# Prefixes scanned by pairs of links, and the small passes over the links moved to GpSimd

## What was changed

Each row of grid parts is now laid out as 65 pairs: two slots with a reset value (+2^60, -2^60) and then the 128 links. VectorE's scan goes over pairs: each step adds both members of a pair to the running sum, and the result lands in the slot of the pair's odd link. The resets take the place of the multiplication by `keep`. The prefixes of the even links are made by GpSimd, as prefix of the pair before plus the value. All negations (h's were on ScalarE) and x's byte pass (it was on ScalarE) are on GpSimd.

```diff
 RESET = 2.0 ** 60
 CHAIN = 3 * P
+PAIRS = P // 2 + 1
+LEAD = 6
+PITCH = LEAD * PAIRS
+LINKS = LEAD + OWN * PITCH
 ROUND_BIAS = 1.5 * 2.0 ** 23
 QMAX = 32767.0
 
@@ -165,9 +169,9 @@
...
-        keep = sb("keep", [P, OWN // 2, P])
-        links = [shared["x_links"][:, :].rearrange("p (n a) -> p n a", a=CHAIN), sb("h_links", [P, OWN, CHAIN])]
+        link_tiles = [shared["x_links"], sb("h_links", [P, LINKS])]
+        links = [tile[:, LEAD:LINKS].rearrange("p (n a) -> p n a", a=PITCH)[:, :, 0:CHAIN] for tile in link_tiles]
...
+        def pair_sums(c):
+
+            return link_tiles[c][:, 0:OWN * PITCH].rearrange("p (s a) -> p s a", a=LEAD)[:, :, LEAD - 2]
+
+        def grid_values(c):
+            return grid_part[c][:, :, 2:2 * PAIRS]
+
+        def even_prefixes(engine, c, i):
+
+            rows = row_parts(PARTS)[i]
+            before = pair_sums(c).rearrange("p (n m) -> p n m", m=PAIRS)[:, rows, 0:P // 2]
+            even = prefix_slots(c)[:, rows, :].rearrange("p n (m e) -> p n m e", e=2)[:, :, :, 0]
+            value = grid_values(c)[:, rows, :].rearrange("p n (m e) -> p n m e", e=2)[:, :, :, 0]
+            return engine.tensor_tensor(even, before, value, ALU.add)
...
+            for c in (X, H):
+                for e, value in enumerate((RESET, -RESET)):
+                    nc.gpsimd.memset(grid_part[c][:, :, e:e + 1], value).then_inc(resets_set, 1)
...
+            def make_x_odd(u, i):
+
+                pool.wait_ge(low_copied[X], G * u + PAIR * (i + 1))
+                rows, late_links = row_parts(PARTS)[i], slice(P // 2, P)
+                nc.gpsimd.tensor_scalar(x_last_bytes(I8)[:, rows, late_links], x_last_bytes(U8)[:, rows, late_links],
+                                        -128.0, 1.0, ALU.mult, ALU.mult).then_inc(x_made_odd, 1)
+
+            def even_values(c, u, i):
+
+                pool.wait_ge(odd_prefixes[c], PARTS * u + i + 1)
+                even_prefixes(nc.gpsimd, c, i).then_inc(prefix_ready[c], 1)
...
             for t in range(EXACT):
-                negate(X, t, 0)
+                for i in range(PARTS):
+                    make_x_odd(t, i)
+                    even_values(X, t, i)
+                    negate(X, t, i)
+                for i in range(PARTS):
+                    even_values(H, t, i)
+                    negate(H, t, i)
                 if t == 0:
                     pool.wait_ge(x_ready, 4)
-                pool.wait_ge(prefix_ready[H], PARTS * (t + 1))
-                negate(X, t, 1)
-                if t == 0:
                     x_diagonal(1)
...
-            def make_x_odd(u, i):
-
-                act.wait_ge(low_copied[X], G * u + PAIR * (i + 1))
-                rows, late_links = row_parts(PARTS)[i], slice(P // 2, P)
-                nc.scalar.activation(x_last_bytes(I8)[:, rows, late_links], x_last_bytes(U8)[:, rows, late_links],
-                                     ACT.Copy, scale=-128.0).then_inc(x_made_odd, 1)
-
-            def negate(c, u, i):
-
-                act.wait_ge(prefix_ready[c], PARTS * u + i + 1)
-                rows = row_parts(PARTS)[i]
-                nc.scalar.mul(minus_slots(c)[:, rows, 0:P - 1], prefix_slots(c)[:, rows, 0:P - 1], -1.0) \
-                    .then_inc(negated[c], 1)
...
-                v.tensor_tensor_scan(links[c][:, rows, :].rearrange("p n (k a) -> p (n k) a", a=3)[:, :, 1],
-                                     keep[:, :, :].rearrange("p n k -> p (n k)"),
-                                     grid_part[c][:, rows, :].rearrange("p n k -> p (n k)"),
-                                     0.0, ALU.mult, ALU.add).then_inc(prefix_ready[c], 1)
+                pairs = grid_part[c][:, rows, :].rearrange("p n (m e) -> p (n m) e", e=2)
+                v.tensor_tensor_scan(pair_sums(c)[:, rows.start * PAIRS:rows.stop * PAIRS], pairs[:, :, 0],
+                                     pairs[:, :, 1], 0.0, ALU.add, ALU.add).then_inc(odd_prefixes[c], 1)
```

More of the change, by code:

```diff
@@ L167, in exact_and_plain @@
         diag = [[sb(f"x_diag{i}", [P, G, OWN, K], F32R) for i in range(2)], [sb("h_diag", [P, G, OWN, K], F32R)]]
-        grid_part = [sb("x_grid_part", [P, OWN, P]), sb("h_grid_part", [P, OWN, P])]
-        keep = sb("keep", [P, OWN // 2, P])
-        links = [shared["x_links"][:, :].rearrange("p (n a) -> p n a", a=CHAIN), sb("h_links", [P, OWN, CHAIN])]
+        grid_part = [sb(f"{k}_grid_part", [P, OWN, 2 * PAIRS]) for k in ("x", "h")]
+        link_tiles = [shared["x_links"], sb("h_links", [P, LINKS])]
+        links = [tile[:, LEAD:LINKS].rearrange("p (n a) -> p n a", a=PITCH)[:, :, 0:CHAIN] for tile in link_tiles]
         sums = [sb("x_sums", [P, OWN]), sb("h_sums", [P, OWN])]
@@ L218, in exact_and_plain @@
         low_copied = [sem("x_low_copied"), sem("h_low_copied")]
+        odd_prefixes = [sem("x_odd_prefixes"), sem("h_odd_prefixes")]
         prefix_ready = [sem("x_prefix_ready"), sem("h_prefix_ready")]
@@ L232, in exact_and_plain @@
         early_sigmoids, early_magnitudes = sem("early_sigmoids"), sem("early_magnitudes")
-        zeroed, bias_zeroed, biases_ready, keep_set = (sem(n) for n in (
-            "zeroed", "bias_zeroed", "biases_ready", "keep_set"))
-        units_set, ones_set, keep_ready = sem("units_set"), sem("ones_set"), sem("keep_ready")
+        zeroed, bias_zeroed, biases_ready, resets_set = (sem(n) for n in (
+            "zeroed", "bias_zeroed", "biases_ready", "resets_set"))
+        units_set, ones_set = sem("units_set"), sem("ones_set")
         ZEROS = (4, 7)
@@ L246, in x_last_bytes @@
         def x_last_bytes(dt):
-            return links[X][:, :, :].bitcast(dt).rearrange("p n (k a) -> p n k a", a=12)[:, :, :, 0]
+            rows = link_tiles[X][:, :].bitcast(dt)[:, 4 * LEAD:4 * LINKS].rearrange("p (n a) -> p n a", a=4 * PITCH)
+            return rows[:, :, 0:4 * CHAIN].rearrange("p n (k a) -> p n k a", a=12)[:, :, :, 0]
         def prefix_slots(c):
@@ L522, in copy_grid @@
                     act.wait_ge(prefix_ready[c], PARTS * (u - 1) + g // PAIR + 1)
-                nc.scalar.mul(bank_slots(grid_part[c], g), groups(bank), -1.0).then_inc(grid_copied[c], 1)
+                nc.scalar.mul(bank_slots(grid_values(c), g), groups(bank), -1.0).then_inc(grid_copied[c], 1)
             def copy_low(c, bank, g, u):
@@ L643, in _ @@
                                    unit[:, 0:1].broadcast_to([P, G * P])).then_inc(zeroed, 1)
[L644 to L648, removed]
             for part in (x_grid, x_low):
@@ L651, in _ @@
                     part(0, g)
-            make_x_odd(0, 0)
             act.wait_ge(loaded, 32)
@@ L672, in _ @@
                         copy_low(H, h_prod[:, g, :], g, t)
-                    negate(H, t, i)
                 if t == 0:
-                    make_x_odd(0, 1)
                     fold_x(0, OWN // 2, OWN)
@@ L691, in _ @@
                             (x_low if part else x_grid)(t + 1, g)
-                    if more_x and part and half == HALVES[0]:
-                        make_x_odd(t + 1, 0)
                 for slot in range(slot + 1, SLOTS_PER_STEP):
                     side_work(t, slot)
-                if more_x:
-                    make_x_odd(t + 1, 1)
                 if t == EXACT - 1:
@@ L1030, in _ @@
                     weight_parts(H)
-                    dve.wait_ge(keep_ready, 1)
+                    dve.wait_ge(resets_set, 4)
                     prefix_sums(X, 0, 0)
@@ L1361, in build_program @@
         shared = {k: ctx.enter_context(nc.sbuf_tensor(k, s, F32)) for k, s in shapes.items()}
-        shared["x_links"] = ctx.enter_context(nc.sbuf_tensor("x_links", [P, OWN * CHAIN], F32))
+        shared["x_links"] = ctx.enter_context(nc.sbuf_tensor("x_links", [P, LINKS], F32))
         shared["gate_abs"] = ctx.enter_context(nc.sbuf_tensor("gate_abs0", [P, T * P], I16))[:, :]
```

## What the kernel has to compute

```python
def step(prev_h, xw_t):                       # recurrence over 32 time steps
    next_h = jnp.tanh(xw_t + prev_h @ Wh)     # xw = x @ Wx + b
    return (next_h, next_h)
...
x = act_qdq(hs)                               # 16 bit fake quantisation by the peak of all tokens
up = act_qdq(x @ lpbq_dequant(w_up).T)
gate = act_qdq(x @ lpbq_dequant(w_gate).T)
sig = fixed_qdq_u16(jax.nn.sigmoid(gate))
gate = act_qdq(gate * sig)
o = act_qdq(gate * up)
return x_in + o @ lpbq_dequant(w_down).T
```

## The kernel as it stood

| what | value |
|---|---|
| median of 3 runs | 466.63 us (465.78 to 466.76) |
| span of the profiled execution, slowest core | 463.3 us |
| spans of the 8 cores | 458.1 to 463.3 us |
| VectorE busy | 424.7 us, 92% |
| ScalarE busy | 384.8 us, 83% |
| TensorE busy | 320.4 us, 69% |
| GpSimd busy | 75.3 us, 16% |
| four scans of a step, 44 in all | 99.3 us |
| sums of h on VectorE (`fold_h`), 22 | 72.5 us, 3,337 ns each |
| sums of x on ScalarE (`fold_x`), 156 | 80.1 us, and 35.2 us of reading the sums |
| last exact step's bias addition starts at | 381.0 us |

### One profiled run, no edit

How to read it: one execution, slowest core, us unless ns; L and a number is a source line. 1 busy time by engine, 2 the same in 40 slices (tenths; PEclk the granted TensorE clock), 3 DMA queues, 4 the chain that set the end, 5 groups by cost and what they waited for, 6 DMA issues and landing times. The chain is left out here.

```text
span 463.3 us, 4553 instructions; the slowest of 8 cores (458.1 to 463.3 us)
## 1 busy us (share of the span) xinstructions
PE 320.4 (69%) x1417; PEld 232.6 (50%) x1417; DVE 424.7 (92%) x662; ACT 384.8 (83%) x750; POOL 75.3 (16%) x47
## 2 busy tenths in 40 slices
PE   2937867947845749939938947947858915989914
PEld 2826766836734624815814723734634702656404
DVE  8899999999999979799899999999999797997885
ACT  6688698897798597997997998998997998975960
POOL 0143140140113140140140140140110110000010
PEclk9987876977875588967987977987886976578966
DMA  7400000000000000000000000000000000000000
GB/s 202 148 1 1 0 1 0 1 1 1 1 0 0 0 2 1 0 0 1 1 0 1 1 0 0 3 0 0 1 1 1 1 0 0 23 0 1 0 1 23
DMA packets 2041, 4.86 MB, mean 10 GB/s; under 512 B 480, under 2 KB 1120, under 8 KB 1888
## 3 DMA queue, kind: packets, MB, share of 16 engines
q1 hardware_dynamic: 2016, 4.56, 3.5%
HBM read 4.30 MB, written 0.26 MB: 10 GB/s over the span
## 5 line engine op out<-in xcount | busy, mean ns | idle before, releaser
L343 POOL TENSOR_SCALAR x_links<-x_links 128x1016 f32<-128x1016 f32 x22 | 35.0, 1590 | 282.8 <-DVE x_links L788 192.9
L556 ACT ACTIVATE x_links<-x_links 128x383 f32<-128x383 f32 x156 | 80.1, 547 | 0.0
L798 DVE TENSOR_REDUCE h_sums<-h_links 128x8 f32<-128x3064 f32 x22 | 72.5, 3337 | 2.7 <-ACT h_links L543 2.7
L433 PE MATMUL side<-hs_all,wT 128*128 128x512 f32 x96 | 54.9, 686 | 25.4 <-ACT gate L589 25.4
L387 PE MATMUL x_prod<-x_diag,st_hh 128*128 128x256 f32 x88 | 40.4, 459 | 24.9 <-ACT x_grid_part L523 24.9
L788 DVE TENSOR_TENSOR_SCAN x_links<-keep,x_grid_part 128x1024 f32<-128x1024 f32 x22 | 50.3, 2286 | 1.6 <-ACT x_grid_part L523 1.6
L788 DVE TENSOR_TENSOR_SCAN h_links<-keep,h_grid_part 128x1024 f32<-128x1024 f32 x22 | 49.0, 2268 | 0.0
L530 ACT COPY x_links<-x_prod 128x512 f32<-128x512 f32 x44 | 37.8, 867 | 11.6 <-PE x_prod L387 11.0
L536 ACT ACTIVATE x_links<-x_links 128x512 int8<-128x512 uint8 x22 | 42.8, 1944 | 0.4
L373 PE MATMUL x_prod<-ones,bias_in 128*128 128x512 f32 x44 | 25.8, 586 | 21.8 <-DVE st_all L769 8.7
L441 PE MATMUL side<-hs_all,wT 128*128 128x512 f32 x48 | 29.6, 745 | 16.2 <-ACT gate L597 16.2
(11 more groups left out here) (192 smaller groups left out, 936.8 us busy)
## 6 DMA issues: line engine op xcount, KB each, us to landing
hs_all<-in_xT_all SPq DMA_DIRECT2D x1, 2048.0 KB, 11.8
gate<-in_w_ffn SPq DMA_DIRECT2D x1, 576.0 KB, 12.8
gate<-in_x_rep SPq DMA_DIRECT2D x1, 352.0 KB, 3.6
gate<-in_wx_rep SPq DMA_DIRECT2D x1, 256.0 KB, 4.5
gate<-in_wh_rep SPq DMA_DIRECT2D x1, 256.0 KB, 5.0
xT_own<-in_xT_own SPq DMA_DIRECT2D x1, 256.0 KB, 12.9
x_own<-in_x_own SPq DMA_DIRECT2D x1, 256.0 KB, 2.8
out<-x_own SPq DMA_DIRECT2D x2, 128.0 KB, 1.7
```

What stands on the lines that cost most here:

```text
L343: nc.gpsimd.tensor_scalar(minus_slots(c)[:, rows, 0:P - 1], prefix_slots(c)[:, rows, 0:P - 1], -1.0, 1.0, ALU.mult, ALU.mult).then_inc(neg ...
L433: nc.tensor.matmul(side[n % SIDE_BANKS][:, :], wT[:, j, m, :], token_chunk(c), start=True, stop=True).then_inc(y_ready, 1)
L556: nc.scalar.activation(row, row, ACT.Copy, accum_out=sums[X][:, n:n + 1]).then_inc(x_rows_summed, 1)
L798: return v.tensor_reduce(sums[H][:, rows], links[H][:, rows, 0:CHAIN - 1], AX.X, ALU.add)
```

## A guess before measuring

VectorE, busy 92% of the span, was taken to bound the exact stage. Gains of 17, 9, 4 and 2 us summed to 32 us, giving 435 us, 8 times in 10 between 427 and 446 us.

## On the chip

Slower: a run takes 8.4% more time than it did.

| | before | after |
|---|---|---|
| median | 466.62 us (465.78 to 466.76) | 504.77 us (504.0 to 507.58) |
| profiled span, slowest core | 463.3 us | 503.3 us |
| VectorE busy | 424.7 us | 440.8 us |
| ScalarE busy | 384.8 us | 314.9 us |
| GpSimd busy | 75.3 us | 257.3 us |

The change makes the kernel slower: ratio 1.084, 95% interval 1.081 to 1.087.

What follows compares the result with a forecast made beforehand.

Steps and rivals of the forecast that it cites:

- A scan of 520 elements takes 1.24 us, 46 us less on VectorE: VectorE's four scans a step: each 1.04 us shorter over pairs, 46 us less VectorE work over 11 steps.
- An addition of 512 takes 0.95 us, a byte pass 0.85 us: GpSimd's new passes, sized at 1.8 ns an element; a step costs GpSimd 15.6 us of about 35.
- The chain on GpSimd ends 11.3 us after the spread starts: GpSimd's additions and negations in series ahead of the reduction of h: h's second half done at 11.3 us.
- Four steps with peak reductions gain 17 us, the others 15: Peak reductions of 6.6 us hide GpSimd's chain: 17 us; steps 1 to 3 9 us, 4, 9, 10 4, first 2.
- The way to the other side: GpSimd's strided additions and byte passes take four to five times the figures, about 36 us a step; near 475 us; slower 0.05.

## Looking back

### Why the prediction was wrong

The prediction said 435 us (427 to 446); 504.8 us was measured, against 466.6 before.

**The main cause.** The small passes on GpSimd (the additions for the even links, the negations and the byte passes) cost 66.8 us, more than twice what the change saved without them (466.6 to 438.0); the prediction had counted with 1.24 us for every scan and a chain on GpSimd that mostly ends before it is needed. With these passes cut to one link of each row from the second step on, the changed kernel took 438.0 us. With them replaced by memsets of about the same length, which read nothing, it took 477.0 us: 39.0 us are the length of the chain on GpSimd, which stands ahead of the reduction of h (24.2 us of waiting there went with it). The other 27.8 us are the mutual waiting of GpSimd and VectorE where both read SBUF. The full passes of the first step stayed in both runs, so their cost comes on top.

**"A scan of 520 elements takes 1.24 us, 46 us less on VectorE".** The pair scan adds over 520 pairs instead of 1,024 links. Right for a scan alone (1.24 us in the median where GpSimd's passes were replaced by memsets), wrong for scans beside GpSimd: 2.55 us on average for h's and 1.76 us for x's, so 99.3 us became 94.0 instead of 54.6. The step left out that the two engines hold each other up. Two added runs on the kernel before show it without any dependency: with idle GpSimd passes that read SBUF, h's scans went from 2.27 to 3.06 us and the time to 481.4 us; with memsets covering the same scans they stayed at 2.27 us and the time at 467.3 us. The Trainium skill states this in "SBUF — State Buffer", section "Who interferes with whom": "A DVE instruction with two SBUF inputs contends with a GpSimd instruction that reads SBUF, not with one that only writes it". The traces of the scans agree, and in both directions: the byte pass went from 1.92 to 2.9 us when a scan was ahead of it. The same section says that `tensor_reduce` never contends on trn2; here the 22 reductions of h kept 3,344 ns in the median against 3,334 before, with GpSimd at work beside them.

**"An addition of 512 takes 0.95 us, a byte pass 0.85 us".** Both were sized at about half. They take at least 1.77 and 1.92 us. The figure came from one element's time in other GpSimd instructions, a multiplication of 2,048 elements by a broadcast mask and the negation; the additions step through their operands in strides of 6 and 2 floats, and the byte pass picks every twelfth byte. They cost 3.5 and 3.7 ns an element, those rows 1.8 and 1.6 ns. Part of this is fixed: cut to 8 elements, an addition took 0.22 and a byte pass 0.24 us, so the other 504 elements cost 3.1 and 3.3 ns each. Which part of the difference is the stride and which the second input was not tried.

**"The chain on GpSimd ends 11.3 us after the spread starts".** It ended after 17.8 us in the step read, and after 16.3 us with memsets of the same length. Length, then, and not blocking, made most of this error. The sum also let the addition for x's second half start at 3.5 us, when its scan ends; GpSimd reached it at 5.9 us, after the first half's addition and negation and a byte pass. The reduction's second half can thus not begin at about 11 but only at about 18 us: VectorE stood idle ahead of the reductions for 25.1 us instead of 2.7 us.

**"Four steps with peak reductions gain 17 us, the others 15".** With GpSimd's passes cut short those four steps gained 15.3 us (from 37.8, 35.6, 35.5 and 35.6 to 34.9, 31.2, 31.2 and 31.9), so VectorE's side of the sum held. In the changed kernel steps 5 to 7 were level (108.9 us before, 109.0 after) and step 8 lost 5.4 us, as the sharing of peaks on GpSimd queued behind the chain; this wait was not in the prediction at all, 8.0 us over two such sharings (3.1 in step 3, 4.9 in step 8). The steps in which nothing hides the chain lost 4.6, 5.1, 8.0, 3.7, 4.8 and 1.5 us (steps 1 to 4, 9 and 10; the 8.0 includes the 3.1 us just named), and step 0, counted as a gain of 2 us, lost 6.5 us.

**The way to the other side.** A slower kernel was thought possible if GpSimd became the longest engine of a step, with additions and byte passes at four to five times the figures, and then near 475 us. The engine was right, the condition was not. Twice the figures and the mutual waiting sufficed, with GpSimd 51% busy: the chain stands in series with VectorE, so its length counts long before GpSimd is full.

**Each half alone.** Moving only the byte pass and h's negations took 495.3 us, its scans 22.1 us longer; pair scans and additions without those moves took 496.4 us, its scans 31.1 us shorter but 23.0 us of waiting ahead of the reduction and 28.9 us ahead of the spread. Neither half is free, together they cost 38.1 us.

**Outside the scans.** VectorE's other instructions took 21.4 us more, which the prediction did not have either. Some 8 us of it lie in the first step and 13 in the ten others. With memsets in place of the passes 8 of these 13 us remained, with the passes cut short 2. Taking the reads away thus did not end the holding-up: beside memsets, which only write, a cast of 0.27 us took 1.55 us, the bias addition of 0.23 us took 1.35 and a negation of 0.28 us took 1.97. So the 27.8 us are the price of the reads alone, and up to 6 of the 39.0 us are such holding-up and not length. Which condition makes a one-input instruction wait stays open; no run varied it.

### What to carry to other kernels

Before work is moved to an idle engine, ask two things besides its load: is the moved pass in series with the bound engine (then its latency counts, however idle the engine), and do the two read SBUF at the same time (then a two-input VectorE instruction waits for the GpSimd pass, and the other way round). Price a pass by a row of the same kind and stride, and where there is none, work the sum out for twice the time as well. What ran freely here were GpSimd passes that only write, beside the scans (though not beside every cast or one-input instruction), and passes of any kind beside the reductions of h and the spread fed from PSUM; even these are free only if they end before anyone needs them.

### What the runs showed of the hardware

- A scan whose two inputs lie in SBUF waits for a GpSimd instruction that reads SBUF, and holds up the next: a pair scan took 1.24 us alone and up to 2.9 us; a negation 1.57 us alone and up to 2.42.
- GpSimd memsets of 128x1024 (0.96 us each) beside single scans of 1,024 elements cost them nothing: 2,266 ns against 2,267.
- An instruction with one tensor input can be held up as well: the bias addition on VectorE over 16 elements with a scalar from SBUF, 0.23 us in the median, took 1.90 us at 235.32 and ended at 237.22, and the byte pass that had started 0.06 us earlier ended at 237.19. A memset on GpSimd does it too: a cast of 128x176, 0.27 us in the median, took 1.55 us and ended 0.1 us after the memset that was running when it started.
- The spread of h, of whose two inputs one comes from PSUM, took 1,215 ns in the median against 1,214 before, with GpSimd's passes beside it.
- On GpSimd the additions of 512 elements at steps of 6 and 2 floats took 1.77 to 1.82 us alone, more than the negation of 1,016 (1.58 us). At 8 elements they took 0.22 and 0.21 us.
